# Second expert layer: the down product as three fp32r passes, with the splitting of its input on ScalarE and GpSimd

### What does this kernel compute?

```python
scores = jax.nn.sigmoid(logits)                     # logits = h @ gate_w.T
...                                                 # top 4 of 8 groups, then top 8 of 32 experts
combine = (jax.nn.one_hot(tki, E, dtype=tkw.dtype) * tkw[..., None]).sum(1)
g = jax.nn.silu(jnp.einsum('th,eih->tei', h, w_gate))
u = jnp.einsum('th,eih->tei', h, w_up)
routed = jnp.einsum('tei,ehi->th', g * u * combine[:, :, None], w_down)
sg = jax.nn.silu(h @ sh_gate.T)
shared = sg * (h @ sh_up.T) @ sh_down.T
return (routed + shared).reshape(B, S, Hd)          # added to x
```

### What was edited?

The down product uses three fp32r passes. Its weights are split into `Dh` and `Dl` ahead of the loop, in place of one fp32 copy. For each pair ScalarE copies the high half `th` of `t_s`, and GpSimd subtracts to get the low half `tl`; the down product waits for `tl` and comes five pairs later. The intermediate product of VectorE goes back to the PSUM bank of the up product. The preparation of a supertile is cut into smaller pieces at other places, and the gathers start three supertiles ahead, one in a pair, in place of two supertiles ahead and two in every other pair.

```diff
-LAG2, RB2, CB2, TB2 = 3, 4, 3, 5
+LAG2, RB2, TB2, HB2 = 5, 4, 4, 5
-SLOTS = dict(cmbA=-5, cmbB=-4, paggr=-3, prstd=-2, pnb=-1, pxn=0, pxT_ps=2, pxT=2, fxl=3, lg=4, sc=5, rt_a=6, rt_b=7,
-             rt_c=8, rt_d=9, c_ps=12, cT=12, accS=3, tp=6, x2=10)
+SLOTS = dict(cmb0=-17, cmb1=-16, cmb2=-14, cmb3=-13, paggr=-13, prstd=-12, pnb=-6, pxnA=-5, pxnB=-4, pxT_ps=0, pxT=1,
+             fxl=2, lg=3, sc=4, rt_a=5, rt_b=6, rt_c=7, rt_d=8, rt_e=9, rt_f=10, rt_g=11, c_ps=13, cT=13,
+             accS=5, tp=7, x2=12)
...
-            Dn = a("Dn", [P, NC2, P])
+            Dh, Dl = (a(n, [P, NC2, P], F32R) for n in ("Dh", "Dl"))
-            rc_s = a("rc_s", [P, CB2, ST])
+            th, tl = (a(n, [P, HB2, ST], F32R) for n in ("th", "tl"))
...
 # GpSimd
+            def low_t(n):
+                pool.wait_ge(F["th"], n + 1)
+                pool.tensor_tensor(tl[:, n % HB2, :], t_s[:, n % TB2, :], th[:, n % HB2, :].bitcast(F32), ALU.subtract)\
+                    .then_inc(F["tl"], 1)
+
             for i in range(NS):
                 for p in range(NC2):
                     for name, j in steps_at(i, p):
                         if name == "prstd":
                             rstd(j)
-                    if i + 2 < NS and p % 2 == 0 and p < 8:
-                        gather(i + 2, p // 2)
+                    if i * NC2 + p >= 1:
+                        low_t(i * NC2 + p - 1)
+                    if i + 3 < NS and 5 <= p < 5 + 2 * TPS:
+                        gather(i + 3, p - 5)
+            low_t(NS * NC2 - 1)
 # ScalarE
+            def high_t(n):
+                act.wait_ge(F["t"], n + 1)
+                if n >= HB2:
+                    act.wait_ge(F["dn"], n - HB2 + 1)
+                copy(th[:, n % HB2, :], t_s[:, n % TB2, :]).then_inc(F["th"], 1)
...
                     act.activation(r_s[:, n % RB2, :], bank[n % 3][:, :], ACT.Silu).then_inc(F["act"], 1)
+                    if n >= 1:
+                        high_t(n - 1)
+            high_t(NS * NC2 - 1)
 # VectorE
                     if n >= TB2:
-                        dve.wait_ge(F["dn"], n - TB2 + 1)
+                        dve.wait_ge(F["tl"], n - TB2 + 1)
...
-                        tt(rc_s[:, m % CB2, :], r, up, ALU.mult).then_inc(F["rc"], 1)
+                        tt(up, r, up, ALU.mult).then_inc(F["rc"], 1)
                         dve.wait_ge(F["rc"], m + 1)
-                        tt(t_s[:, n % TB2, :], rc_s[:, m % CB2, :], bcb[:, p - 1, :], ALU.mult).then_inc(F["t"], 1)
+                        tt(t_s[:, n % TB2, :], up, bcb[:, p - 1, :], ALU.mult).then_inc(F["t"], 1)
 # TensorE
             def down_product(n):
                 j, p = n // NC2, n % NC2
-                pe.wait_ge(F["t"], n + 1)
+                pe.wait_ge(F["tl"], n + 1)
                 if p == 0 and j >= 1:
                     pe.wait_ge(F["accS"], j)
-                mm(bank[6][:, :], Dn[:, weights_of(p), :], t_s[:, n % TB2, :], start=(p == 0), stop=(p == NC2 - 1))\
-                    .then_inc(F["dn"], 1)
+                w = weights_of(p)
+                three(bank[6][:, :], Dh[:, w, :], Dl[:, w, :], th[:, n % HB2, :], tl[:, n % HB2, :], start=(p == 0),
+                      stop=(p == NC2 - 1)).then_inc(F["dn"], 1)
```

More of the change, by code:

```diff
@@ L279, in decoder_kernel @@
         s_w = [sem(f"expert_in{i}") for i in range(WB)]
-        s_b = [sem(f"expert_bias_in{i}") for i in range(BB)]
         s_xg = [sem(f"sorted_in{i}") for i in range(XB)]
@@ L297, in decoder_kernel @@
         A = {n: sem("at_" + n) for n in (
-            "xn xb xT xh xl kv_ps kvh kv cq_ps cq k_ps kst v_ps vh s_ps max sm exp sum rden p pT_ps ph "
+            "xn xT xh xl kv_ps kvh kv cq_ps cq k_ps kst v_ps vh s_ps max sm exp sum rden p pT_ps ph "
             "u_ps uh o_ps x1 bst mva eps rstd xs").split()}
@@ L302, in decoder_kernel @@
         F = {n: sem("f2_" + n) for n in (
-            "up gate act rc t dn accS tp x2 cmb1 cmb bst pstat prstd pnb pxn pxT_ps fxh xT fxl lg sc cw c_ps cT "
+            "up gate act rc t th tl dn accS tp x2 cmb1 cmb bst pairs pstat prstd pnb pxn pxT_ps fxh xT fxl lg sc cw c_ps cT "
             "chain").split()}
@@ L314, in f2_dst @@
             if g < NG - 1:
-                hi, lo = ((Gh, Gl), (Uh, Ul), (Dn, None))[g // 4]
+                hi, lo = ((Gh, Gl), (Uh, Ul), (Dh, Dl))[g // 4]
                 c = g % 4 * 4
-                return [(hi[:, c:c + 4, :], lo[:, c:c + 4, :] if lo is not None else None, slice(0, 4))]
-            return [(hi[:, NP2:NC2, :], lo[:, NP2:NC2, :] if lo is not None else None, slice(n, n + 1))
-                    for n, (hi, lo) in enumerate(((Gh, Gl), (Uh, Ul), (Dn, None)))]
+                return [(hi[:, c:c + 4, :], lo[:, c:c + 4, :], slice(0, 4))]
+            return [(hi[:, NP2:NC2, :], lo[:, NP2:NC2, :], slice(n, n + 1))
+                    for n, (hi, lo) in enumerate(((Gh, Gl), (Uh, Ul), (Dh, Dl)))]
         def f2_bank(g):
@@ L390, in load_expert @@
                              W2[ds(e, 1), :, :].rearrange("e (c p) d -> p e c d", p=P)).then_inc(s_w[b % WB], 16)
-                sp.dma_start(bcur[:, b % BB, :].unsqueeze(1), bT[:, ds(e, 1), :]).then_inc(s_b[b % BB], 16)
+                sp.dma_start(bcur[:, b % BB, :].unsqueeze(1), bT[:, ds(e, 1), :]).then_inc(s_w[b % WB], 16)
             def load_sorted(b):
@@ L539, in w_high @@
                 if part == 0:
-                    pool.wait_ge(s_w[b % WB], 32 * (b // WB + 1))
+                    pool.wait_ge(s_w[b % WB], 48 * (b // WB + 1))
                 if part == 0 and b >= 2:
@@ L570, in _, with gather @@
             pool.wait_ge(s_y[1], 16 * (NBK // 2))
[L572 to L579, removed]
+            def gather(j, k):
+                t, c = k // 2, k % 2
+                if j >= 2 and k == 0:
+                    pool.wait_ge(F["cmb"], TPS * (j - 1))
+                pool.indirect_dma_start(
+                    out=yg[:, j % 2, t, c, :], out_offset=None, in_=ys,
+                    in_offset=bass.IndirectOffsetOnAxis(ap=posi[:, j * TPS + t, c:c + 1], axis=0))\
+                    .then_inc(s_yg[j % 2][t // 2], 16)
             def rstd(j):
@@ L586, in rstd @@
                 pool.tensor_tensor(mvp[:, :, 1], mvp[:, :, 1], mhalf[:, 0:TPS], ALU.pow).then_inc(F["prstd"], 1)
-            for t in range(TPS):
+            for t in range(2 * TPS):
                 gather(0, t)
             rstd(0)
-            for t in range(TPS):
+            for t in range(2 * TPS):
                 gather(1, t)
             rstd(1)
+            for t in range(2 * TPS):
+                gather(2, t)
+            def low_t(n):
+                pool.wait_ge(F["th"], n + 1)
+                pool.tensor_tensor(tl[:, n % HB2, :], t_s[:, n % TB2, :], th[:, n % HB2, :].bitcast(F32), ALU.subtract)\
+                    .then_inc(F["tl"], 1)
             for i in range(NS):
@@ L777, in _ @@
                 if c == 0:
-                    act.wait_ge(s_b[b % BB], 16 * (b // BB + 1))
+                    act.wait_ge(s_w[b % WB], 48 * (b // WB + 1))
                 act.wait_ge(B["up"], n + 1)
@@ L783, in _, with normalise @@
                     .then_inc(B["r"], 1)
-            def normalise(j):
+            def normalise(j, h):
                 act.wait_ge(F["pnb"], j + 1)
@@ L789, in normalise @@
                     act.wait_ge(F["pxT_ps"], j)
-                for t in range(TPS):
+                for t in (2 * h, 2 * h + 1):
                     ins = act.activation(xnp[:, t, :], x_all[:, j * TPS + t, :], ACT.Identity, bias=nb[:, t, :],
@@ L815, in acc_out @@
                 copy(accS[:, :], bank[6][:, :]).then_inc(F["accS"], 1)
-            for g in (*range(8), NG - 1):
+            def high_t(n):
[3 more added lines that the diff above has]
+                copy(th[:, n % HB2, :], t_s[:, n % TB2, :]).then_inc(F["th"], 1)
+            for g in range(NG):
                 act.wait_ge(s_f2ps, g + 1)
@@ L822, in _ @@
             act.activation(warm[:, :], one[:, :], ACT.Sigmoid)
-            normalise(0)
+            normalise(0, 0)
+            normalise(0, 1)
             prep_x(0)
@@ L826, in _ @@
             prep_c(0)
+            normalise(1, 0)
+            normalise(1, 1)
             for i in range(NS):
@@ L832, in _ @@
                     for name, j in steps_at(i, p):
-                        if name == "pxn":
-                            normalise(j)
+                        if name in ("pxnA", "pxnB"):
+                            normalise(j, "AB".index(name[3]))
                         if name == "pxT":
@@ L1100, in _, with combine @@
                 dve.wait_ge(s_f2ps, g + 1)
[L1101 to L1108, removed]
+                dve.wait_ge(s_f2h, g + 1)
+                for hi, lo, part in f2_dst(g):
+                    ins = tt(lo, f2_bank(g)[:, part, :], hi.bitcast(F32), ALU.subtract)
                 ins.then_inc(s_f2l, 1)
             pc = Chain(dve, F["chain"])
[L1113 to L1126, removed]
+            def combine(j, t):
```

(42 more changed lines are left out.)

### What does the profiler show before the change?

One profiled execution on the slowest core, in us unless ns is written; L12 is line 12 of the kernel. 1 busy time (PEld: TensorE's weight loads), 2 busy tenths in 40 slices (PEclk: granted clock), 3 DMA queues, 4 the chain that ended last, 5 costly groups with the idle time before them and its releaser, 6 DMA issues.

```text
span 763.1 us, 10990 instructions
## 1 busy us (share of the span) xinstructions
PE 677.7 (89%) x3510; PEld 489.5 (64%) x3510; DVE 545.0 (71%) x1285; ACT 352.5 (46%) x627; POOL 345.7 (45%) x401
## 2 busy tenths in 40 slices
PE   6968899999807999999993599999999999999997
PEld 5845566667605777777772376666666666666664
DVE  4268766668515899999965579696969697877664
ACT  3654566555203666666653253435252534344321
POOL 4021376768875999999965432213040404000000
PEclk9987999999966999999997599999999999999999
DMA  9900210000013555666411295537382909090910
GB/s 239 357 0 1 66 54 30 28 25 32 33 45 96 149 168 182 207 184 181 144 44 43 67 210 125 127 95 172 86 180 56 209 28 236 20 207 15 206 46 14
DMA packets 73816, 84.14 MB, mean 110 GB/s; under 512 B 15058, under 2 KB 42684, under 8 KB 73759
## 3 DMA queue, kind: packets, MB, share of 16 engines
q1 hardware_dynamic: 68536, 74.93, 37.9%
q0 software_dynamic: 4096, 8.40, 4.1%
q10 hardware_dynamic: 1126, 0.11, 0.1%
HBM read 64.48 MB, written 18.87 MB: 109 GB/s over the span
## 4 chain that ended last, share of the span: by engine, by line
PE 60%; POOL 17%; DVE 10%; issue 6%; ACT 4%; DMA 2%; SPq 0%; ACTq 0%; POOLq 0%; DVEq 0%
PE bank L1526 15%; PE bank L1313 7%; PE bank L1315 7%; PE bank L1314 7%; POOL h1h L565 6%; PE bank L1241 4%; POOL W2l L550 3%; PE score_banks L1315 3%; PE score_banks L1313 3%; PE score_banks L1314 3%; PE bank L1399 2%; POOL W2h L545 2%; ACT sm L711 2%; PE bank L1352 2%; POOL x_sorted L523 2%
## 5 line engine op out<-in xcount | busy, mean ns | idle before, releaser
L844 ACT ACTIVATE r_s<-bank 128x512 f32<-128x512 f32 x136 | 81.3, 598 | 163.5 <-PE bank L1315 160.2
L1526 PE MATMUL bank<-t_s,Dn 128*128 128x512 f32 x272 | 138.4, 591 | 0.0
L1095 DVE TENSOR_TENSOR h1l<-r,h1h 128x512 fp32r<-128x512 f32 x92 | 113.1, 1247 | 17.9 <-POOL h1h L565 17.9
L1313 PE MATMUL bank<-fxh,Gh 128*128 128x512 f32 x136 | 99.5, 731 | 0.0
L1231 DVE TENSOR_TENSOR t_s<-rc_s,bcb 128x512 f32<-128x512 f32 x128 | 88.6, 692 | 4.4
L1229 DVE TENSOR_TENSOR rc_s<-r_s,score_banks 128x512 f32<-128x512 f32 x85 | 58.0, 682 | 40.5 <-PE score_banks L1315 23.8
L565 POOL TENSOR_SCALAR h1h<-r 128x512 fp32r<-128x512 f32 x92 | 74.4, 812 | 21.0 <-ACT r L782 19.0
L584 POOL TENSOR_TENSOR mvp<-mvp,meps 128x4 f32<-128x4 f32 x8 | 1.6, 198 | 179.8 <-DVE mvp L1133 179.8
L523 POOL DMA_INDIRECT x_sorted<-xsb,posi x64 | 63.8, 998 | 35.4 <-DVE xsb L1026 22.9
L576 POOL DMA_INDIRECT yg<-y_sorted,posi x64 | 64.2, 1003 | 24.9 <-issue 18.4
L1526 PEld LDWEIGHTS bank<-t_s,Dn 128*128 128x128 f32 x272 | 51.3, 189 | 12.5 <-issue 1.4
(11 more groups left out here) (278 smaller groups left out, 1630.5 us busy)
## 6 DMA issues: line engine op xcount, KB each, us to landing
bcb<-c_rows SPq DMA_DIRECT2D x128, 256.0 KB, 7.5
wraw<-in_L_xattn_W SPq DMA_DIRECT2D x46, 256.0 KB, 2.9
x_sorted<-wraw SPq DMA_DIRECT2D x1, 5888.0 KB, 20.0
xg<-x_sorted SPq DMA_DIRECT2D x23, 256.0 KB, 3.5
y_sorted<-ysb SPq DMA_DIRECT2D x23, 256.0 KB, 3.1
ctxb<-in_ctx SPq DMA_DIRECT2D x8, 256.0 KB, 5.4
out<-x_all SPq DMA_DIRECT2D x8, 256.0 KB, 2.3
x_all<-in_x SPq DMA_DIRECT2D x2, 512.0 KB, 5.4
```

What stands on the lines that cost most here:

```text
L844: act.activation(r_s[:, n % RB2, :], bank[n % 3][:, :], ACT.Silu).then_inc(F["act"], 1)
L1095: tt(h1l[:, n % NB1, :], r1[:, n % RB1, :], h1h[:, n % NB1, :].bitcast(F32), ALU.subtract)\
L1313: mm(dst, wh, xh, start=start, stop=False)
L1526: mm(bank[6][:, :], Dn[:, weights_of(p), :], t_s[:, n % TB2, :], start=(p == 0), stop=(p == NC2 - 1))\
```

### How long did it take before?

| | before |
|---|---|
| median of 3 runs | 766.38 us (764.87 to 768.06) |
| profiled execution, own time | 764.79 us |
| its span | 763.1 us |
| busy in the span: PE, DVE, ACT, POOL | 677.7, 545.0, 352.5, 345.7 us |
| busy from 560 to 600 us (40 us): PE, DVE, ACT, POOL | 40.00, 31.54, 16.72, 8.96 us |
| granted TensorE clock in those 40 us | 1.00 |
| first and last of five products of the shared expert on VectorE, six supertiles apart | at 476.3 and 718.5 us |

### Did it help?

Slower: a run takes 3.0% more time than it did.

| | before | after |
|---|---|---|
| median of 10 runs | 765.0 us (761.74 to 768.06) | 787.52 us (781.59 to 792.56) |
| ratio, 95% interval | | 1.0299 (1.0264 to 1.0334) |
| span of the profiled execution | 763.1 us | 783.7 us |
| first product of the shared expert on VectorE | 439.4 us | 449.7 us |
| last such product (supertile 7), and from it to the end | 718.5, 44.6 us | 741.1, 42.6 us |

The kernel is 3% slower. The two traces stand level within 0.2 us up to 395 us and part in three places: the first product starts 10.3 us later, seven supertiles take 12.3 us more (291.4 against 279.1 us), and the end is 2.0 us shorter, which gives the 20.6 us between the spans. Of the 12.3 us the first supertile has 4.8 (41.7 against 36.9 us) and the other six have 7.5.

A forecast was written before the change was run, and what follows sets the result against it. The prediction took TensorE, busy in all 40.00 us from 560 to 600 us, to set the pace in the second expert layer. It summed 766.4 - 27 + 4 = 743 us, between 736 and 758, with chance 0.88 for faster.

The forecast's parts named there:

- 4 us of costs: Set against the 27 us gain: 2 us at the start, 1 us at the end and 1 us for bursts.
- The saving on TensorE: Down product of the second expert layer: 0.68 us for 0.88, saving 0.20 us in each of 136 pairs, 27 us in all.
- VectorE has the same operations, near 32 us: VectorE's load in a supertile of the second expert layer: operations unchanged, near 32 us, so within 37.0 us.
- the others must keep up with 37.0 us: Check per supertile against TensorE's new 37.0 us: ScalarE under 30, VectorE near 32, GpSimd 34 us, which fits.
- 1 us for bursts: Allowance of 1 us set against the gain for bursts, with no place in the kernel named.
- 2 us at the start: Loss of 2 us at the start, where eight more gathers stand ahead of GpSimd's first subtraction.
- 1 us at the end: Loss of 1 us at the end, where copy and subtraction lengthen the last chain.
- The way to the other side: GpSimd's traffic stretches one VectorE product per pair from 0.69 to 1.25 us: 41.1 us a supertile, about 776; slower had 0.08.
- a forecast of 37.0: One supertile of the second expert layer falls from 40.4 to about 37.0 us, with TensorE setting the pace.

### Why was the prediction wrong?

The forecast was 743 us, from 27 us saved on TensorE and 4 us of costs. Measured were 787.5 us against 765.0 before: slower, where faster was forecast.

**The saving on TensorE was sized rightly.** It said that three fp32r passes take 0.68 us where plain fp32 took 0.88, so that a pair falls from 2.24 to 2.04 us. In the trace after, undisturbed pairs are 2.04 us apart. With the three costs below taken away in one kernel (the subtraction itself left out, so that it is no complete kernel) it took 748.3 us.

**The step that failed is "VectorE has the same operations, near 32 us".** The main cause of the outcome is that GpSimd's new subtraction held up small operations of VectorE. With the subtraction left out (the low half zero) the kernel took 764.4 us, 23.1 us less than changed, and a supertile 39.0 us instead of 41.6. With a subtraction of two unrelated tiles in its place, for which no other engine waits, it took 788.5 us: the traffic costs, not the longer chain. The forecast had weighed this conflict over SBUF, the port for short, for the two large products of a pair alone; they read one input from PSUM and kept their 0.69 us. The small operations of the preparation read two inputs from SBUF, and the ones that meet the subtraction last until it is over (in the cases followed they end 0.10 to 0.17 us behind it). In a supertile that still gathers, the routing's 128x128 product grew from 0.28 to 1.87 us, its first addition from 0.28 to 0.65, and eight combine operations from 0.35 to 0.52 each: 1.6 + 0.4 + 1.4 = 3.4 us. In supertile 6 (counted from 0), which gathers nothing, the product kept its 0.28 us, but two other operations of the routing grew to 1.36 and 1.37 us.

These 3.4 us could have hidden in the slack of VectorE's mean load (34.2 of 40 us from 480 to 680 us). The 1.4 us of the combine come ahead of the routing, where VectorE still has idle time (0.43 and 0.89 us in supertile 3). The 2.0 us of the routing could not hide: from 590 to 605 us VectorE was busy for 14.31 of 15 us, and over the eight pairs there it needed 2.42 us a pair. The sentence "the others must keep up with 37.0 us" was a check against a mean, and the bound was local.

The Trainium skill, "SBUF — State Buffer", section "Who interferes with whom", says that a VectorE instruction with two SBUF inputs contends with a GpSimd instruction that reads SBUF and that one with at most one SBUF input, outside the two-port modes, does not. The runs agree: 1.87 us for the small product with two SBUF inputs, 0.69 for the large ones with one, beside the same subtraction, and 0.28 us for the small one where GpSimd wrote one column in its place. The section "SBUF: two separate sides" of that page says that whichever starts first holds the shared pair of ports for its whole instruction. In supertile 6 the trace agrees: operations recorded 0.04 and 0.07 us behind the start of a subtraction ended behind its end. In supertile 3 the small product is recorded from 598.55 us, ahead of the subtraction at 598.97, and still ended behind it, so the recorded starts alone don't tell who holds the port.

**"1 us for bursts" missed the order.** VectorE's addition of the finished sum to the residual had moved to pair 12, and TensorE's transposes of pair 13 wait for it in order. TensorE was idle there for 2.0 to 3.0 us, 2.7 in the mean, in each of six supertiles, and VectorE for up to 1.8 us behind it. With the addition at pair 9 alone the kernel took 773.6 us, 13.9 less. With the old fp32 down product the same order left TensorE full and a supertile at 40.3 us, and without the subtraction the wait was 0.55 us: the order costs most when VectorE is late, and the port makes it late. A supertile took 41.6 us with both costs, 39.5 with the order mended, 39.0 without the subtraction and 38.3 with neither. The gains of 2.1 and 2.6 us come to 3.3 together, so the two can't be parted into shares.

**"2 us at the start" was 10.3 us.** The price was taken from GpSimd's queue, where eight more gathers stand ahead of the first subtraction. But the first combine of supertile 2 had also been put ahead of VectorE's first product, which then waited 12.05 us for the gathered rows. With four of the gathers issued earlier the kernel took 779.3 us, 8.2 less. "1 us at the end" was about right: with 17 pairs at 0.20 us saved, the stretch from the last supertile's first product to the end should have become 17 x 0.20 - 1 = 2.4 us shorter, and it became 2.0 us shorter.

**The way to the other side** named in the forecast, at 776 us, was of the right kind, GpSimd's traffic on VectorE, but named the wrong operation: a product with an input in PSUM, which stayed as it was. It had a chance of 0.08 for all ways of being slower.

With the three costs taken away a supertile took 38.3 us against a forecast of 37.0. TensorE still waits there for 1.0 us in each supertile for ScalarE's copy of the finished sum, which stands behind two loads of activation tables of 1.28 us each. The kernel before had no such wait and the forecast had no term for it; no run took it away. A complete kernel with the start and the order mended and the subtraction kept, or with it moved from GpSimd, was not tried.

### What carries over to other kernels?

Before elementwise work goes to GpSimd, list every VectorE operation in the same stretch that reads two SBUF tensors, the small ones first: each can be held until the GpSimd operation ends, whatever its own size (here 0.28 us became 1.87). Check the load of an engine in its densest stretch and not over the period, and for each wait of an in-order engine ask how far ahead of it the awaited operation stands in the other engine's order. When work is prefetched further ahead, look at its first use, where nothing hides it.

### What did the runs show of the hardware?

- A VectorE product of 128x128 with both inputs in SBUF took 1.86 to 1.90 us in the five supertiles where it met GpSimd's subtraction of two SBUF tensors and 0.28 us in the two where it fell between subtractions; with a one-column write in place of the subtraction it took 0.28 us in all. The subtraction itself took 1.29 us, also where it read two weight tiles.
- Writing VectorE's intermediate result to PSUM cost next to nothing: 0.694 us against 0.682 for the first product and 0.691 against 0.692 for the second, and with the input in PSUM the second was not held.
- TensorE's passes were 0.43 us apart and not 0.23 (the 1.2 GHz level, not 2.4) from 606.39 to 609.38 us, behind an idle time of 2.76 us; behind one of 2.75 us that ended at 563.58 us they stayed 0.23 apart. The wait alone does not decide it. The supertile with the slow passes took 43.5 us, the one before it and the one after it 41.5.
